# Text encoder: the second MLP products of a layer move into the next layernorm's stage

## What was changed

The second products of layer l leave the stage of its layernorm 2 and become the `source` of the layernorm that follows: layernorm 1 of layer l+1, or the final one. For two chunks the source form gets an order of its own: products of the first half, of the second half's first output tile, mean of the first half, the second half's other output tile, variance of the first half, and so on; VectorE and the final part of ScalarE follow suit. b2 is copied aside because the layer's vectors are loaded for the next layer in the stage where it is still needed; that load (`at_once`) is issued at the stage's start, and the next w2 after the source products are made.

```diff
@@ -177,8 +177,8 @@
 
 class Source:
 
-    def __init__(self, src, w, n_in, drain):
-        self.src, self.w, self.n_in, self.drain = src, w, n_in, drain
+    def __init__(self, src, w, n_in, drain, landed=None):
+        self.src, self.w, self.n_in, self.drain, self.landed = src, w, n_in, drain, landed
 
 
 def keep_warm(nc, m, bank, products):
@@ -189,7 +189,7 @@
 
 
 def layernorm(nc, m, src, dst, chunks, gamma=None, beta=None, fold=None, work=None, ahead=None, vectors=None,
-              then=None, behind=None, twice=False, beside=None, source=None, spread_first=False):
+              then=None, behind=None, twice=False, beside=None, source=None, spread_first=False, at_once=None):
@@ -258,9 +258,9 @@
                 pe.wait_ge(inner_std, c + 1)
             spread(inv[c], spread_at(c)).then_inc(spread_ready, 1)
 
-        def source_products(c):
+        def source_products(c, js=range(KD)):
             o, n = chunks[c]
-            for j in range(KD):
+            for j in js:
                 for k in range(source.n_in):
                     ins = nc.tensor.matmul(m.bank(SOURCE[KD * c + j], n), source.w(k, j), source.src(k, o, n),
                                            start=k == 0, stop=k == source.n_in - 1)
@@ -330,7 +330,23 @@
 
         @block.tensor
         def _(pe):
-            if source:
+            if source and source.landed:
+                pe.wait_ge(*source.landed)
+            if source and n_ch == 2:
+                source_products(0)
+                source_products(1, (0,))
+                mean(pe, 0)
+                source_products(1, (1,))
+                variance(pe, 0)
+                keep_warm(nc, m, 7, 1)
+                mean(pe, 1)
+                keep_warm(nc, m, 7, 1)
+                spread_out(pe, 0)
+                keep_warm(nc, m, 7, 2)
+                variance(pe, 1)
+                keep_warm(nc, m, 7, 2)
+                spread_out(pe, 1)
+            elif source:
                 source_products(0)
                 source_products(1)
                 mean(pe, 0)
@@ -369,9 +385,11 @@
             if behind:
                 behind[1](pe, normed, *behind_sems)
 
-        if ahead or (then and then.behind):
+        if at_once or ahead or (then and then.behind):
             @block.sync
             def _(sp):
+                if at_once:
+                    at_once(sp)
                 if source:
                     sp.wait_ge(source_ready, KD * n_ch)
                 if ahead:
@@ -427,6 +445,8 @@
                 for c in range(n_ch):
                     square(c)
                     if gamma and c == last:
+                        if vectors:
+                            act.wait_ge(*vectors)
                         shift(0)
                     deviation(c)
                 for c in range(1, n_ch if gamma else 0):
@@ -480,6 +500,16 @@
 
             if source:
                 source_link = linker(dve, source_step)
+            if source and n_ch == 2:
+                add_source(0)
+                centre(0)
+                add_source(1)
+                invert(0)
+                centre(1)
+                scale(0)
+                invert(1)
+                scale(1)
+            elif source:
                 add_source(0)
                 add_source(1)
                 centre(0)
@@ -557,6 +587,7 @@
     m.gathered = [nc.alloc_semaphore("gathered%d" % i, num=GATHER_SEM + 60 + i) for i in range(4)]
     m.fetched = [nc.alloc_semaphore("fetched%d" % i, num=GATHER_SEM + 70 + i) for i in range(16)]
     m.eps = nc.alloc_sbuf_tensor("eps", [P, 2], F32)
+    m.b2 = nc.alloc_sbuf_tensor("b2", [P, KD], F32)
     m.scrap = nc.alloc_sbuf_tensor("scrap", [P, 1], F32)
     m.share = nc.alloc_sbuf_tensor("share", [P, 4 * P], F32)
     with stage(nc, "vectors_landed", "share_cleared") as (block, vectors_landed, share_cleared):
@@ -763,9 +794,14 @@
     a = m.s1[0:STATE, 1, 0:1]
     L = LVEC
     lv = lambda name, k: m.lvec[:, L[name] + k:L[name] + k + 1]
-    chunks = [(0, nt)]
-
-    def encoder_layer(layer, first_ahead, last=False):
+    b2 = m.b2[:, :]
+
+    def second(landed):
+
+        return Source(full(hid), lambda k, j: w2[:, k, j * P:j * P + P], 8, add_to(nc, m, x, lambda j: b2[:, j:j + 1]),
+                      landed)
+
+    def encoder_layer(layer, first_ahead, first=False, last=False):
 
 
         def landed(name):
@@ -806,31 +842,35 @@
                 nc.vector.tensor_tensor(x[:, j, :], x[:, j, :], m.bank((2, 7)[j], nt), ALU.add)
 
         layernorm(nc, m, full(x), full(xn), halves, lambda k: lv("ln1_s", k), lambda k: lv("ln1_b", k), work=work,
-                  vectors=landed("layer_vectors"), ahead=first_ahead,
+                  vectors=landed("layer_vectors"), ahead=first_ahead, source=None if first else second(
+                      (m.landed["down"], layer * 16 * len(FETCHED["down"]))),
+                  at_once=None if first else lambda sp: fetch_layer(sp, m, d, "layer_vectors", layer),
                   behind=(("input_ready", "decay_step", "scanned", "mixed"), mix, rate, scan))
+        def up_drain(j, o, n, acc, link):
+            if j == 0 and o == 0:
+                nc.scalar.copy(b2, m.lvec[:, L["b2"]:L["b2"] + KD])
+            return nc.scalar.activation(hid[:, j, o:o + n], acc, ACT.Gelu, bias=lv("b1", j))
+
         layernorm(nc, m, full(x), full(xn), halves, lambda k: lv("ln2_s", k), lambda k: lv("ln2_b", k), work=work,
                   ahead=None if last else lambda sp: fetch_layer(sp, m, d, "state_mix", layer + 1),
                   then=Products(
                       lambda k, j: w1[:, k, j * P:j * P + P], 8,
-                      lambda j, o, n, acc, link: nc.scalar.activation(hid[:, j, o:o + n], acc, ACT.Gelu,
-                                                                      bias=lv("b1", j)),
-                      landed("up"), hidden=hid, second_w=lambda k, j: w2[:, k, j * P:j * P + P],
-                      second_drain=add_to(nc, m, x, lambda j: lv("b2", j)), second_landed=landed("down"),
+                      up_drain, landed("up"),
                       behind=None if last else lambda sp: fetch_layer(sp, m, d, "up", layer + 1)))
 
     def start_ahead(layer):
         def ahead(sp):
-            fetch_layer(sp, m, d, "layer_vectors", layer)
             fetch_layer(sp, m, d, "down", layer)
         return ahead
 
-    encoder_layer(0, lambda sp: fetch_scan(sp, m, d))
+    encoder_layer(0, lambda sp: fetch_scan(sp, m, d), first=True)
     with nc.Fori(1, LAYERS - 1) as layer:
         encoder_layer(layer, start_ahead(layer))
-    encoder_layer(LAYERS - 1, start_ahead(LAYERS - 1), True)
+    encoder_layer(LAYERS - 1, start_ahead(LAYERS - 1), last=True)
     h4 = m.h[:, :, :].rearrange("p k (b t) -> p k b t", t=SEQ)
     layernorm(nc, m, full(x), lambda k, o, n: h4[:, k, o // TEXT:(o + n) // TEXT, 1 + PATCHES:SEQ], halves,
-              lambda k: m.v("lnf_s", k), lambda k: m.v("lnf_b", k), fold=TEXT, work=work)
+              lambda k: m.v("lnf_s", k), lambda k: m.v("lnf_b", k), fold=TEXT, work=work,
+              source=second((m.landed["down"], LAYERS * 16 * len(FETCHED["down"]))))
 
 
 def pieces(base, n):
```

More of the change, by code:

```diff
@@ L50 @@
 GATHER_SEM = 109
-SEMS = 24
+SEMS = 28
 SEM0 = 110
```

## The program it belongs to

```python
for l in range(4):
    x = x + ssm(layernorm(x, ln1_s[l], ln1_b[l]), A_diag[l], B[l], C[l], D[l])
    h = layernorm(x, ln2_s[l], ln2_b[l])
    h = jax.nn.gelu(jnp.einsum('btd,df->btf', h, w1[l]) + b1[l], approximate=False)
    x = x + h @ w2[l] + b2[l]
return layernorm(x, lnf_s, lnf_b)
```

## Where the time went without the edit

| | |
|---|---|
| time, median of 3 | 1571.03 us (1569.22 to 1571.53) |
| the profiled execution: its time | 1570.81 us |
| the profiled execution: its span | 1569.0 us |
| PE busy | 1357.6 us, 87% |
| DVE busy | 818.8 us, 52% |
| ACT busy | 598.1 us, 38% |
| second MLP products of the text encoder (PE L293) | 256 records, 55.9 us |
| their drains (DVE L530, 128x256) | 16 of about 0.48 us |
| granted TensorE clock, 60 to 90 us | 1.00 of full |
| granted TensorE clock, 90 to 100 us | 0.83 of full |

### One profiled run, no edit

How to read it: one execution, slowest core, us unless ns; L and a number is a source line. 1 busy time by engine, 2 the same in 40 slices (tenths; PEclk the granted TensorE clock), 3 DMA queues, 4 the chain that set the end, 5 groups by cost and what they waited for, 6 DMA issues and landing times. The chain is left out here.

```text
span 1569.0 us, 23875 instructions
## 1 busy us (share of the span) xinstructions
PE 1357.6 (87%) x8142; PEld 896.7 (57%) x8220; DVE 818.8 (52%) x1943; ACT 598.1 (38%) x1373; POOL 531.8 (34%) x655
## 2 busy tenths in 40 slices
PE   7999998967888799988846899899999968779998
PEld 4766775523444456777724578666666535446554
DVE  2123124779999857334345559523331469964222
ACT  3353435864656412233321134351341123334233
POOL 1000001259999800555537056100001057740000
PEclk9999999989999998899965899999999989999999
DMA  8111106200000021699932000110000200000000
GB/s 284 37 38 64 54 1 264 99 0 0 1 1 1 1 83 31 184 291 288 290 115 83 27 1 2 55 54 1 1 28 0 107 1 2 2 1 1 1 0 29
DMA packets 54910, 99.01 MB, mean 63 GB/s; under 512 B 11527, under 2 KB 33720, under 8 KB 52384
## 3 DMA queue, kind: packets, MB, share of 16 engines
q1 hardware_dynamic: 38304, 78.21, 14.5%
q0 software_dynamic: 5568, 9.60, 2.4%
q10 hardware_dynamic: 10944, 9.97, 1.8%
HBM read 76.75 MB, written 26.41 MB: 66 GB/s over the span
## 5 line engine op out<-in xcount | busy, mean ns | idle before, releaser
L188 PE MATMUL ps<-pick,ident_bf 128*128 128x512 bf16 x589 | 164.8, 392 | 37.6 <-ACT big L2369 13.0
L188 PEld LDWEIGHTS ps<-pick,ident_bf 128*128 128x128 bf16 x667 | 64.0, 102 | 106.8 <-issue 22.8
L1175 POOL TENSOR_TENSOR s<-s,wa 128x690 f32<-128x690 f32 (+1 forms) x64 | 107.2, 1692 | 16.4 <-DVE s L1211 15.3
L1079 PE MATMUL ps<-s,ident 128*128 128x345 f32 (+1 forms) x256 | 96.8, 490 | 17.6 <-POOL s L1175 17.3
L1650 PE MATMUL ps<-big 128*128 128x128 f32 x608 | 84.7, 282 | 21.6 <-DMA big<-in_experts 11.5
L1650 PEld LDWEIGHTS ps<-big 128*128 128x128 f32 x608 | 73.6, 191 | 32.9 <-issue 21.8
L913 POOL TENSOR_TENSOR xn<-s 128x1104 f32<-128x1104 f32 x2 | 5.0, 2514 | 257.6 <-SPq L94 257.6
L1623 POOL DMA_INDIRECT big<-x_rows,block_idx x76 | 77.8, 1024 | 32.0 <-POOL idle L1622 22.5
L293 PE MATMUL ps<-big,wa 128*128 128x256 f32 (+1 forms) x352 | 86.0, 405 | 0.6 <-ACT s L234 0.6
L1123 ACT ACTIVATE s<-big,small 128x340 f32<-128x340 f32 (+1 forms) x120 | 64.8, 591 | 34.4 <-DVE s L1211 22.7
L293 PEld LDWEIGHTS ps<-big,wa 128*128 128x128 f32 x352 | 66.7, 190 | 18.4 <-issue 0.8
(11 more groups left out here) (358 smaller groups left out, 3129.6 us busy)
## 6 DMA issues: line engine op xcount, KB each, us to landing
big<-in_experts SPq DMA_DIRECT2D x76, 256.0 KB
y_rows<-zeros SPq DMA_DIRECT2D x1, 13824.0 KB, 37.9
big<-in_experts SPq DMA_DIRECT2D x76, 128.0 KB
y_rows<-big ACTq DMA_DIRECT2D x76, 128.0 KB
wa<-in_w SPq DMA_DIRECT2D x8, 1024.0 KB, 4.8
wb<-in_pick SPq DMA_DIRECT2D x1, 2048.0 KB, 12.7
wa<-in_fc_q SPq DMA_DIRECT2D x2, 1024.0 KB, 6.2
wb<-in_mw SPq DMA_DIRECT2D x1, 2048.0 KB, 8.2
```

The source lines that it names most:

```text
L188: nc.tensor.matmul(m.bank(bank), m.ident_bf[:, :], m.pick[:, 0:BANK], start=True, stop=True)
L1079: ins = nc.tensor.matmul(m.bank(Y, width[g]), m.ident[:, :], seen[s % 3][:, e * width[g]:(e + 1) * width[g]], start=False, stop=i == PAIRS ...
L1175: nc.gpsimd.tensor_tensor(both(seen[s % 3], width[g]), both(state[s % 3], width[g]), c_rows[:, 2 * i:2 * i + 2, 0:width[g]], ALU.mult).the ...
```

## Measured

Change in run time: +0.42%.

The changed kernel takes 1577.11 us (median of 6, 1573.02 to 1577.93) against 1570.65 us before (median of 6, 1564.64 to 1572.85), a ratio of 1.0042, 95% interval [1.0022, 1.0062]. The forecast was 1575.8 us with a range of 1570.5 to 1580.5.

What follows compares the result with a forecast made beforehand. TensorE was taken to set the pace, with a three-engine layernorm chain after its products. Stage change 0.17, mean 0.87 and chain 0.15 made 1.2 us a boundary, 4.8 us over four: 1575.8 us, range 1570.5 to 1580.5.

Steps and rivals of the forecast that it cites:

- The first half's mean in the product stream: Between the second half's products at each layer boundary: 4 of 8 mean records, adding about 0.87 us at full clock.
- The second half's chain: Layernorm after the last product: stays whole, ending at 8.2 us, about 0.15 us more than the 8.06 before.
- The move of the stage change: Ahead of the second products, uncovered: TensorE waits for the last GELU, 0.67 us against 0.50, adding 0.17 us.
- The sum: At each of four layer boundaries: 0.17 + 0.87 + 0.15 = 1.2 us more, 4.8 us in all.
- The lower clock in the new tail: After the products: TensorE idle up to 1.35 us may lower the clock earlier; eight mean records 3.40 us, not 1.97.
- The way to the faster side: Second half's chain takes about 6.9 us, returning 0.4 us a boundary: 1569.5 us; faster by over 0.2% given 0.13.

## Review

### Why the prediction was right

**The outcome and its main cause.** The forecast was slower by 4.8 us, 1575.8 us in a range of 1570.5 to 1580.5; measured were 1577.11, 6.46 us more than before, of which 4.51 us are located: the four boundaries between layers take 1.14, 1.25, 1.18 and 0.94 us longer (first one 22.91 to 24.05 us, from the last GELU of a layer to the state products of the next). The main cause is the half-by-half order, not the move. With the products left in the next layernorm's stage but both halves made first and then normalised side by side, the first boundary took 23.01 us and all four only 0.40 us more than before; so the order accounts for 4.11 of the 4.51 us.

**The first half's mean in the product stream, said to cost 0.87 us at each boundary.** Right. Its four records took 1.03 us with an overlap into the next, and products plus mean 14.97 us against 14.01. With that mean made twice every boundary grew by another 0.86 us. The second products keep TensorE busy without a gap, so there is no hole into which the mean could slip. Before, the first half's mean stood in the tail behind the products, but there the two halves' chains already ran in parallel over the engines.

**The second half's chain, said to stay whole and to be longer by 0.15 us because ScalarE works through the first half's gamma and beta first.** The hold-up on ScalarE is real, but the tail came out shorter and not longer: 7.96 us from the last drain's start to the state products, where 8.2 were predicted; before, 8.06 passed from the first mean to the state products. The steps came in the order foretold and a little earlier each. Counted from the last product's end, the variance ended at 3.55 us (3.6 was said), gamma and beta at 4.40 (4.5), the reciprocal at 5.19 (5.4), the spread at 6.35 (6.45). The price of ScalarE's order is 0.65 us: with the root put ahead of the gamma and beta, it started 0.50 instead of 1.19 us after the start of the variance records, and the boundary fell to 23.40 us. That is the largest cost after the mean, and one that a swap takes back.

**The move of the stage change (where all engines meet) to the front, said to add 0.17 us because the last GELU ends later after its product than the old drain on VectorE.** Small, as said: in the kernel with both halves made first, where only the move is left, the first boundary grew by 0.10 us. It is better seen as a trade. In that kernel the move costs 1.31 us at the front (0.72 of it shows when the kernel before merely waits for the last GELU) and 0.11 for the new start of the product stream, and at the back it gives 1.32 (the tail falls from 9.10 to 7.78 us). Of this, 1.24 come from the first means, which start 0.20 us ahead of the last drain instead of 1.04 behind its start.

**The sum.** Cause by cause, for the first boundary of the changed kernel: 22.91 before, +0.10 for the move, +0.86 for the mean, +0.65 for ScalarE's order, which makes 24.52; it took 24.05, so that 0.47 us are what the overlap gives back (the first half's centring, squares and variance no longer stand in the tail). The 0.47 is what is left over, not a measurement of its own. The overlap is worth half a microsecond and is paid for with one and a half. In the prediction's own three terms the rows give 0.28 for the move (1.32 at the front less the 1.04 that lay between the last drain's start and the means before), 0.96 for the mean and -0.10 for the chain, where it said 0.17, 0.87 and 0.15. They add up to 1.14 against 1.2: that the sum fits so closely is partly luck, since two terms taken 0.1 too small cancel against one taken 0.25 too large.

**The lower clock in the new tail, held possible.** It did not come there. The lower of the two levels came at two of the layer stages in either kernel, in the layernorm ahead of the hidden products: eight mean records took 3.40 and 3.29 us at 94.93 and 149.44 us before, and 3.51 and 3.47 at 42.48 and 206.27 us after, where at the full clock they take 1.97. The one at 42.48 us stands ahead of anything that the change moves. The Trainium skill, page "TensorE: Matmul & The Clock Gate", section "Part 1: The HAM clock gate", says that the monitor's window runs freely and isn't reset when a kernel starts, so that the point at which the level changes varies from run to run. The six traces of this case agree: among four equal layers the spells fell on the second and third before, the first and fourth after, and in the other four kernels on the fourth alone, on the first and second, on none, and on the second and fourth. So no change in their number can be put down to the move; two on each side, at 1.4 to 1.55 us each, cancel here.

**The way to the faster side, a tail of 6.9 us.** That is the second half's chain running unhindered. It didn't come: the shortest tail from the last drain was 7.28 us (81.67 to 88.95, with the root ahead), and even that kernel's first boundary stayed 0.49 us above before.

**What stays open.** Between the 4.51 us of the boundaries and the 6.46 of the medians lie 1.95 us that no row explains. The interval of the ratio reaches from 3.5 to 9.7 us, and a fit of time against mean granted clock over 77 executions gives 4.1 us, give or take 1.5, so the rest may be nothing but clock. For all five kernels compared with the one before, the extra at the boundaries lies inside that fit's interval (4.51 for 4.1, 0.40 for 0.6, 1.88 for 1.1, 7.93 for 8.1, 3.33 for 3.4), which speaks for this. But the fit takes the clock as given, and whether a kernel's own order moves its mean clock was not tested: the ten executions with the mean made twice were never below 0.954, while 19 of 31 of the kernel before were.

### What to carry to other kernels

When the chains of two halves already share the engines, starting one of them earlier inside a stream that keeps TensorE full took its full TensorE time from the stream here (0.86 us for four records at each of four places); what can be gained is the work on other engines. Before splitting, look for what the first half's late steps do on an in-order engine to the second half's early ones: here a root behind two ScalarE instructions for gamma and beta cost 0.65 us at a boundary, more than the 0.47 left over for the overlap. Even with the root put ahead, the first boundary took 23.40 us, against 23.01 with both halves side by side. And where the whole time follows the granted clock, read distances between marked instructions in stretches at the same clock, and not span against span.

### What the runs showed of the hardware that was not expected

- On one chip the kernel before ranged over 15 us (1561.3 to 1576.59) in 31 executions, and the time followed the mean granted clock: 0.960 to 0.962 went with 1561 to 1566 us, 0.949 to 0.952 with 1570 to 1577. A kernel with 3.4 us more work at its boundaries (the mean made twice) had a lower median (1572.64 us) than the changed kernel without it in an earlier session (1577.11), as its mean clock was 0.959 against 0.952. Whether the added records had a part in that clock is open.
- Moving a stage change from one end of a gapless stream of products to the other cost 1.31 + 0.11 us at one end and gave 1.32 at the other; of the 1.31, 0.72 is the last GELU standing uncovered.
- In six traces of four equal layers the lower clock came in none, one or two of them, and not in the same ones; each time it cost 1.4 to 1.7 us.
